# Two attention layers on one core: the normalisation ahead of the feed-forward part moved from VectorE to ScalarE, with a new order of all steps and a new table of banks

### Which function is being tuned?

```python
def _layer(x, wqkv, qs, ksc, wo, lg, lb, w1, b1, w2, b2):
    h = shift_token(x)                       # second half of the channels from the token before
    q, k, v = jnp.split(h @ wqkv, 3, axis=-1)        # 8 heads of 64
    q, k = rotary_xpos(l2norm(q) * qs, l2norm(k) * ksc)
    x = x + local_attention(q, k, v) @ wo            # window of 128, looks one window back
    h = shift_token(x)
    mu, var = h.mean(-1, keepdims=True), h.var(-1, keepdims=True)
    h = (h - mu) / jnp.sqrt(var + 1e-05) * lg + lb   # the normalisation that moves
    a, g = jnp.split(h @ w1 + b1, 2, axis=-1)
    return x + (a * gelu(g)) @ w2 + b2
```

### What was edited?

`norm`, z = (x - mean) * rstd in two instructions of 128x128, leaves DVE and becomes two `activation` calls on ACT with a scale of rstd and a bias of -mean * rstd. The bias is made by two more instructions on POOL in `root_x`, and `root_x` now signals twice. `add_o` waits for the `norm` of the tile before. All four lists of `ORDER_L` and the table `BANK_L` are written anew; only what the lists say below is quoted.

```diff
+            def norm(tile):
+                after(act, done["root_x"], tile, per=2)
+                after(act, filled["z"], tile, back=1)
+                nc.scalar.activation(z[:, 0:P], X[tile.s][:, 0:P], ACT.Identity, scale=rstd[:], bias=offset[:])
+                nc.scalar.activation(z[:, P:D], xs2[:], ACT.Identity, scale=rstd[:], bias=offset[:]).then_inc(done["norm"], 1)
...
-            def norm(tile):
-                after(dve, done["root_x"], tile)
-                after(dve, filled["z"], tile, back=1)
-                V.tensor_scalar(z[:, 0:P], X[tile.s][:, 0:P], meanvar[:, 0:1], rstd[:], ALU.subtract, ALU.mult)
-                V.tensor_scalar(z[:, P:D], xs2[:], meanvar[:, 0:1], rstd[:], ALU.subtract, ALU.mult).then_inc(done["norm"], 1)
...
             def add_o(tile):
+                after(dve, done["norm"], tile, back=1)
                 after(dve, filled["wo"], tile)
...
             def root_x(tile):
                 after(pool, done["stats"], tile, per=3)
                 after(pool, done["norm"], tile, back=1)
+                G.tensor_tensor(offset[:], meanvar[:, 0:1], MINUS[:], ALU.mult)
                 G.tensor_tensor(rstd[:], variance[:], HALF[:], ALU.pow).then_inc(done["root_x"], 1)
+                after(pool, done["root_x"], tile, per=2, ahead=-1)
+                G.tensor_tensor(offset[:], offset[:], rstd[:], ALU.mult).then_inc(done["root_x"], 1)
```

More of the change, by code:

```diff
@@ L64 @@
     "SP": [(0, "load"), (3, "shift"), (3, "late"), (5, "store")],
[L65 to L70, removed]
[1 row of a table removed]
+    "PE": [(5, "widen0"), (5, "widen1"), (3, "project_o"), (2, "turn_p1"), (0, "turn_x"), (2, "turn_p0"), (1, "turn_q"),
+           (0, "project_k"), (5, "narrow"), (4, "turn_z_first"), (1, "ready_score"), (4, "turn_z_last"), (1, "score"),
+           (2, "weigh0"), (2, "weigh1"), (2, "weigh2"), (2, "weigh3"), (0, "project_v"), (4, "widen2"), (0, "turn_k"),
+           (0, "project_q")],
+    "ACT": [(1, "square_q"), (0, "age_k"), (4, "norm"), (5, "gelu"), (0, "keep_x"), (1, "keep_q"), (0, "square_k"),
[2 rows of a table added]
            (2, "keep_p1"), (0, "sum_k"), (0, "rotate_k"), (3, "stats"), (5, "add_f"), (1, "max0"), (1, "max1"), (1, "max2"),
[2 rows of a table removed]
-           (0, "root_k"), (0, "add_k"), (0, "scale_k"), (3, "root_x"), (5, "finish"), (1, "share0"), (1, "share1"),
-           (1, "diagonal0"), (1, "diagonal1")],
[2 rows of a table added]
+           (2, "diagonal3"), (4, "add_b2"), (0, "root_k"), (0, "add_k"), (0, "scale_k"), (3, "root_x"), (5, "finish"),
+           (1, "share0"), (1, "share1"), (1, "share2")],
 }
@@ L236, in adaln_block @@
         ZERO = sb("ZERO", [P, 1])
+        MINUS = sb("MINUS", [P, 1])
         modT = sb("modT", [P, B, 2 * KC])
@@ L270, in adaln_block @@
         moments, meanvar = sb("moments", [P, 2, 6]), sb("meanvar", [P, 2])
-        variance, rstd = sb("variance", [P, 1]), sb("rstd", [P, 1])
+        variance, rstd, offset = sb("variance", [P, 1]), sb("rstd", [P, 1]), sb("offset", [P, 1])
         SHARED = 6144
@@ L318, in adaln_block @@
         ROWS_STORED = 2 * DEPTH + 1
-        NCONST = 7 + 2 * DEPTH
+        NCONST = 8 + 2 * DEPTH
         WM = [rotary_work[:, c * 6 * D:(c + 1) * 6 * D] for c in range(KC)]
@@ L484, in _ @@
             run_tiles(sp, "A", ORDER_A["SP"], {"a_load": a_load, "a_modulation": a_modulation, "a_keep_x1": a_keep_x1, "a_store": a_store}, SEGMENTS_A)
-            places = {step: (d, k) for k, (d, step) in enumerate(ORDER_L["DVE"])}
-            assert places["norm"] < (places["add_o"][0] + 1, places["add_o"][1])
             assert dict((step, d) for d, step in ORDER_L["SP"])["shift"] <= 3
@@ L939, in _ @@
             steps = {"keep_x": keep_x, "square_q": partial(square, 0), "square_k": partial(square, 1), "keep_v": keep_v, "keep_k": keep_k, "age_k": age_k,
-                     "keep_q": keep_q, "keep_o": keep_o, "affine": affine, "gelu": gelu}
+                     "keep_q": keep_q, "keep_o": keep_o, "norm": norm, "affine": affine, "gelu": gelu}
             steps.update({f"exp{b}": partial(probs, b) for b in range(PAIRS)})
@@ L952, in _ @@
             V.memset(HALF[:], -0.5).then_inc(consts_ready, 1)
+            V.memset(MINUS[:], -1.0).then_inc(consts_ready, 1)
             V.memset(zeros, 0.0).then_inc(consts_ready, 1)
@@ L1188, in stats @@
                 after(dve, done["stats"], tile, per=3, ahead=-1)
-                after(dve, done["root_x"], tile, back=1)
+                after(dve, done["root_x"], tile, back=1, per=2)
                 V.tensor_scalar(variance[:], meanvar[:, 1:2], EPS_LN, None, ALU.add).then_inc(done["stats"], 1)
-            def norm(tile):
-                after(dve, done["root_x"], tile)
-                after(dve, filled["z"], tile, back=1)
-                V.tensor_scalar(z[:, 0:P], X[tile.s][:, 0:P], meanvar[:, 0:1], rstd[:], ALU.subtract, ALU.mult)
-                V.tensor_scalar(z[:, P:D], xs2[:], meanvar[:, 0:1], rstd[:], ALU.subtract, ALU.mult).then_inc(done["norm"], 1)
             def gate(m, tile):
@@ L1217, in _ @@
             steps = {"rotate_q": partial(rotate, 0), "rotate_k": partial(rotate, 1), "sum_q": partial(square_sums, 0), "sum_k": partial(square_sums, 1),
-                     "add_o": add_o, "stats": stats, "norm": norm, "add_f": add_f}
+                     "add_o": add_o, "stats": stats, "add_f": add_f}
             steps.update({f"max{b}": partial(rowmax, b) for b in range(PAIRS)})
```

### What did one profiled run look like?

How to read it: one execution, slowest core, us unless ns; L and a number is a source line. 1 busy time by engine, 2 the same in 40 slices (tenths; PEclk the granted TensorE clock), 3 DMA queues, 4 the chain that set the end, 5 groups by cost and what they waited for, 6 DMA issues and landing times.

```text
span 3323.2 us, 84307 instructions
## 1 busy us (share of the span) xinstructions
PE 3176.3 (96%) x25436; PEld 2433.4 (73%) x25436; DVE 2807.2 (84%) x8628; ACT 2068.8 (62%) x5116; POOL 2515.7 (76%) x2636
## 2 busy tenths in 40 slices
PE   5999999789999999999999999999999999999998
PEld 3666666457777777777777777777777777777777
DVE  5999999678888888888888888888888888888885
ACT  3555555346666666666666666666666666666664
POOL 3888888677777776777677777887878787878785
PEclk8999999889999999999999999999999999999999
DMA  6211111100000000000000001111111111111110
GB/s 223 68 45 43 44 44 43 37 15 24 24 24 24 24 24 24 24 24 23 24 24 24 24 25 34 36 37 37 36 37 36 37 38 35 38 35 40 34 42 30
DMA packets 153068, 124.98 MB, mean 38 GB/s; under 512 B 22580, under 2 KB 149032, under 8 KB 152368
## 3 DMA queue, kind: packets, MB, share of 16 engines
q1 hardware_dynamic: 146352, 110.67, 10.9%
q10 hardware_dynamic: 6272, 8.93, 0.9%
HBM read 77.51 MB, written 42.02 MB: 36 GB/s over the span
## 4 chain that ended last, share of the span: by engine, by line
PE 75%; DVE 12%; issue 8%; POOL 2%; ACT 1%; DVEq 1%; DMA 0%; SPq 0%; POOLq 0%; ACTq 0%
PE bank L540 26%; PE bank L736 17%; PE bank L744 10%; PE bank L547 7%; PE bank L709 7%; PE bank L688 5%; DVE shared L1055 2%; DVE a_den L1044 1%; DVE a_den L1042 1%; DVE z L1010 1%; DVE a_moments L999 1%; DVE a_moments L1075 1%; DVE shared L1036 1%; DVE gated L1070 1%; DVEq L362 1%
## 5 line engine op out<-in xcount | busy, mean ns | idle before, releaser
L540 PE MATMUL bank<-WQKV,xT 128*128 128x512 f32 x1536 | 745.9, 609 | 4.9 <-DVE rotary_work L1109 4.4
L1301 POOL TENSOR_TENSOR rnorm<-clamped,HALF 128x8 f32<-128x8 f32 x256 | 420.4, 1642 | 431.0 <-DVE clamped L1126 430.8
L736 PEld LDWEIGHTS bank<-zT,W 128*128 128x128 f32 x5632 | 661.6, 193 | 61.9 <-issue 59.6
L736 PE MATMUL bank<-zT,W 128*128 128x128 f32 x5632 | 673.8, 276 | 1.8 <-ACT zT L919 1.8
L1314 POOL TENSOR_TENSOR shared<-shared,share_of 128x512 f32<-128x512 f32 x512 | 543.6, 1080 | 89.9 <-DVE shared L1161 89.9
L905 ACT ACTIVATE shared<-shared,negmax 128x256 f32<-128x256 f32 x1024 | 507.4, 499 | 25.4 <-DVE negmax L1145 23.8
L540 PEld LDWEIGHTS bank<-WQKV,xT 128*128 128x128 f32 x1536 | 264.4, 192 | 215.3 <-issue 214.5
L1324 POOL TENSOR_TENSOR shared<-shared,IDENT 128x256 f32<-128x256 f32 x512 | 377.5, 757 | 0.0
L1308 POOL TENSOR_TENSOR qk<-qk,rnorm 128x512 f32<-128x512 f32 x256 | 289.1, 1129 | 103.7 <-DVE qk L1116 93.7
L1145 DVE CUSTOM_DVE_ANT_0 shared<-bank,MASK 128x256 f32<-128x256 f32 x1024 | 365.7, 419 | 0.1
L744 PEld LDWEIGHTS bank<-W,shared 128*128 128x128 f32 x1280 | 243.0, 190 | 90.8 <-issue 58.8
(11 more groups left out here) (141 smaller groups left out, 6788.8 us busy)
## 6 DMA issues: line engine op xcount, KB each, us to landing
X<-xl_rows SPq DMA_DIRECT2D x128, 128.0 KB, 2.2
X<-in_x SPq DMA_DIRECT2D x64, 128.0 KB, 2.1
x_tiles<-ax SPq DMA_DIRECT2D x64, 128.0 KB, 1.7
xl_rows<-axl SPq DMA_DIRECT2D x64, 128.0 KB, 1.7
XS<-xl_rows SPq DMA_DIRECT2D x128, 64.0 KB, 2.4
xm_rows<-X SPq DMA_DIRECT2D x128, 64.0 KB, 1.6
xs<-xm_rows SPq DMA_DIRECT2D x128, 64.0 KB, 1.8
xl_rows<-X SPq DMA_DIRECT2D x64, 128.0 KB, 1.7
```

The source lines that it names most:

```text
L540: mm = nc.tensor.matmul(held(tile, key)[:, 0:cols], lhsT[c], rhs[c], start=(c == 0), stop=(c == len(lhsT) - 1))
L736: mm = nc.tensor.matmul(held(tile, key)[:, k * P:(k + 1) * P], W1[:, tile.l, c, at:at + P], zT[:, c], start=(c == 0), stop=(c == KC - 1))
L1301: G.tensor_tensor(rnorm[q][:], clamped[q][:], HALF[:].to_broadcast((P, LH)), ALU.pow).then_inc(done[f"root_{key}"], 1)
```

### What were the times without the change?

| | us |
|---|---|
| median of 3 runs | 3326.53 (3323.44 to 3328.26) |
| the profiled execution | 3325.04 |
| its span, first to last instruction | 3323.2 |
| PE busy | 3176.3 |
| mean granted clock of TensorE | 0.988 of full speed |

### Faster or slower?

The kernel now needs 1.2% less time.

The changed kernel takes 3285.31 us (median of 4 runs, 3284.76 to 3285.79), the kernel before 3324.99 us beside it (4 runs, 3323.24 to 3328.26). The ratio is 0.9881, with an interval from 0.9868 to 0.9893: 39.7 us, or 1.2%, faster. The forecast was 3281 us.

A forecast was written before the change was run, and what follows sets the result against it. PE was taken to bound ordinary slots, with 53.8 us lost in the layers. Steady slots 0, returns 38.8 and first slots 7 sum to 45.8 us saved, giving 3281 us on the median; range 3266 to 3307.

The forecast's parts named there:

- Steady slots 0: Ordinary slots: PE's steps keep their durations and only change places, so the pitch stays 20.13 us, a change of 0.
- The claim of `project_k` on `gate`: Every slot: `project_k` newly needs `gate2`, the tightest input; it holds with 0.25 us to spare.
- rival C: Slower, chance 0.11: `norm` on ACT taking 0.6 us more delays `project_k` behind `gate2` every slot; 3363 us at DVE's price.
- `norm` on ACT 0.87 us: On ACT in each tile: both `norm` instructions take 0.87 us together, bounds 0.6 and 2.1 us.
- The return, -38.8: 12 loop returns: PE stops 1.25 us each, leaving 15.0 of 53.8 us lost; DVE's late `gate` and slow clock go.
- The 12.2 us that the prediction left "with the same places": Rest of the 53.8 us lost in the layers, beyond listed waits of 26.9 and 14.7 us, put at returns and joints.
- One expected sign: DVE at a loop return: its stall at `sum_q` should still show, but shorter than the 4.24 us of before.
- Rival B: Returns, chance 0.17: PE's stop stays 2.24 us with the slow clock, only 14.7 + 7 us are saved; 3305 us.
- `turn_p1` no longer claims the bank of `gate`: Returns and three joints outside the loops: `turn_p1` stops waiting for `gate`, a wait of 14.7 us in 15 times.
- POOL did not begin to stall: POOL's grown loop could begin to stall at returns, up to 3 us late with `share3`; the sum would stay.
- The first slots, -7: Pipeline fill: one wait covers another in three slots and 2.2 us of widening leave slot 4; -7 us, bounds 2 and 9.
- The end "the same length as before": Slot 128 to the end: 61.5 us as before, although 2.2 us of widening move into the last slots; change 0.

The follow-up runs named there:

- e8: After, with two more 128x128 activations in each tile's `norm` on ACT, written to a tile that nothing reads; 3313.75 us.
- e1: Before, with only `norm` moved from DVE to ACT and its offset to POOL, lists and banks otherwise unchanged; 3327.01 us.
- e2: After's lists and banks, with `norm` put back on DVE between its second and third mask copies; 3280.09 us.
- the repeats: Second runs on one chip: e12 (after again) 3284.19 us, and e13 (after with `norm` on DVE again) 3283.59 us.
- e3: After, with PE's `widen0` and `widen1` moved from the head of a slot to the end of the one before, same order; 3302.34 us.
- e7: After, with PE's return put behind `weigh3`, same order of work, other cut; 3338.07 us.
- e4: Before, with PE's `widen0` and `widen1` moved from the end of a slot to the head of the next, same order; 3331.44 us.
- e6: After, with `sum_q` on DVE moved from the head of a slot to the end of the one before; 3330.22 us.
- e12: After, unchanged, run once more beside e13 on the same chip; 3284.19 us.
- e13: After with `norm` back on DVE, the kernel of e2, run again on the same chip as e12; 3283.59 us.
- e9: After, with `widen2` placed ahead of `project_v` on PE; 3284.75 us.
- e10: After, with `widen2` ahead of `project_v` on PE and `norm` back on DVE; 3281.06 us.
- e11: The kernel of e10, with `square_q` on ACT moved from the head of a slot to the end of the one before; 3286.63 us.

### Why was the prediction right, step by step?

The forecast of 3281 us was 4 us low. It stands on a median of before of 3326.53 us, 1.5 over the one measured beside the change; by the spans it took 6.3 us too much (45.8 against 39.5): 2.1 ahead of the first `turn_x`, 4.1 at the end and 1.6 at the returns were missing, and the first slots gave 1.4 more.

- **Steady slots 0**: right, 20.12 us. The claim of `project_k` on `gate` holds, and e8 measures its margin: 0.60 to 0.66 us in the length of `norm`, where rival C put its threshold at 0.6.
- **`norm` on ACT 0.87 us**: right. The source line has a median of 482 ns, and the second starts 0.39 us behind the first:

```profile
L916 ACT ACTIVATE z<-X,offset,rstd x128: 478/482/512, 710.1 to 3257.1; 128x128 f32<-128x128 f32 x128
```

The estimate by the Trainium skill, page "ScalarE: Activation LUTs", was 479 ns, and the trace agrees. Its rule to keep additions and products on VectorE would have made the move dear (rival C); here e1, e2 and the repeats show no price beyond a few us. But the prediction's row against the rule, 1060 ns on DVE, is not DVE's own price: the last section shows that each of these instructions ended with one of POOL's.
- **The return, -38.8**: measured -37.2. An ordinary slot is 20.12 us (160.96 for eight), a little less than the 20.13 of the prediction, so 55.0 us were lost before and 17.8 are now. Of these 14.9 are the 12 stops of PE, from start to start, and 15.0 were forecast. The other 2.9 stand mostly at `turn_q` and `project_k` of the slots behind a return; the forecast had nothing there. The 12.2 us that the prediction left "with the same places" are about half the four slow stretches and half the part of the waits that the list does not count. One expected sign was weaker: DVE's wait ahead of `sum_q` is 4.02 us, hardly shorter than 4.24. But it ends 1.31 us behind the start of `widen0` (1761.04 against 1759.73), where an ordinary slot has 0.83, so DVE is 0.5 us late and not the 1.5 of the reckoning.
- The mechanism is borne out for the cut on PE (16 records of run-ahead, their length now 3.05 us) by e3 and e7, and for DVE's part by e4 and e6. Rival B is out. That `turn_p1` no longer claims the bank of `gate` was not tested alone; the traces show that its waits fell from 14.7 to 0.4 us.
- POOL did not begin to stall (0.3 us from its branch to its first instruction) although its loop has grown. By the Trainium skill, page "Runtime: NRT & Kernel Launch", section "Instruction fetch mechanics", a taken branch stalls when its target lies outside the fetched window. By that POOL's target still lies inside; no run here says where the bound is.
- **The first slots, -7**: -8.4, but the number is in part luck. It is the order here too: from the first L650 row to the first row of widening e1, with the old order, has 90.4 us, as before (90.5), while e2 has 82.3 and after 82.2. The six waits of `turn_p1` behind `turn_q` (5.9 us) are gone as forecast, but other waits grew, and PE is idle for only 1.9 us less in this stretch (22.6 against 24.4). The other 6.5 us are busy time: 2.2 is the widening that left slot 4, and some 4.3 come from the clock, slow for 21.7 us in place of 32.5, which the forecast did not have.
- **The end "the same length as before"**: the term that failed, +4.1. The prediction had seen that 2.2 us of widening move into the last slots, and then took the end as no longer for it. The last slots are full enough for them to show: from slot 128 on PE has 208 records of widening in place of 188, and it is idle for 12.1 us against 11.6. The other 1.5 us are a slow clock in the last product. The last widening and the last product in after, then the last product in after's other trace (e12) and in before:

```profile
3267.77 5.15 PE L735 MATMUL bank<-zT,W 128*128 128x128 f32 x44 [0.99 <-ACT zT L924]
3275.00 3.52 PE L743 MATMUL bank<-W,shared 128*128 128x256 f32 x10 [2.08 <-DVE hid_tail L1208]
```

```profile
3275.65 2.40 PE L743 MATMUL bank<-W,shared 128*128 128x256 f32 x10 [2.08 <-DVE hid_tail L1208]
```

```profile
3316.09 2.40 PE L744 MATMUL bank<-W,shared 128*128 128x256 f32 x10 [1.56 <-DVE hid_tail L1207]
```

The same ten records took 2.40 us in e12, whose end is 63.9 us long: 2.5 over before, about the moved widening and the added idle time. The wait ahead of the product is 2.08 us where before had 1.56, so it is not new. No run changed the end alone. The moved 2.2 us also mean that this part of the first slots' gain was none: it came back at the end.
- **2.1 us ahead of the first `turn_x`**: not forecast. By the first L650 row it is 638.0 in before, 640.1 in after, but 639.2 in the same kernel's other trace (e12) and 638.2 in e13's, so I count it as spread between executions.

### What carries over to other kernels?

Where engines run one program each in a loop, look for a stop of each engine at the return. Here PE, ACT and DVE had one and POOL had none, and what the stops cost was decided by where each list is cut. Put PE's cut behind long matmuls, put the others' cuts where they would idle anyway and never behind a step that waits late, and look that the stops lie beside each other: in a chain (e6) they add. Moving the cut is free to try and was worth up to 53 us here, while moving 272 us of work off an engine that was not waited for was worth nothing. Taking away PE's stop alone brought a loss in e4 and nothing in e9, because the next engine's was still there.

### What did the runs show of the hardware?

- From its branch in phase L to its first instruction PE took 3.4 to 5.2 us, ACT 2.4 to 3.7 us, DVE 2.8 to 4.1 us and POOL 0.3 us, in the traces of all kernels here. PE's longest, over 4.7 us, are in e7, e9, e10 and e11; why is open.
- Mask copies on DVE got slower where `norm` no longer stood between them. The groups of the mask copy and of POOL's share, in after, and of the same mask copy in e2:

```profile
L1167 DVE COPY_PREDICATED shared<-BEYOND,shared 128x256 f32<-128x256 int32 x512 | 404.3, 801 | 0.0
...
L1315 POOL TENSOR_TENSOR shared<-shared,share_of 128x512 f32<-128x512 f32 x512 | 584.8, 1170 | 62.1 <-DVE shared L1167 62.1
```

```profile
L1159 DVE COPY_PREDICATED shared<-BEYOND,shared 128x256 f32<-128x256 int32 x512 | 239.5, 479 | 0.0
```

801 ns against 479 ns for the same instruction; before had 554 ns and 281.7 us. So 122.6 of the 272 us that `norm` gave back to DVE went here, and 20 more to a small operation of 128x8 (L1132, 251 ns against 174), which is as long in e2 and so belongs to the order; some 36 us I did not place. How long a mask copy takes hangs on POOL. In after, the 68 copies that run while POOL stands idle take 430 ns on average, and the 346 that lie wholly beside its work 966 ns (up to 1.2 us in layer 2). POOL's product of the shares takes 1170 ns on average against 1080 in before.

The traces also show of what kind this is. The second instruction of `norm` in e10, where it is on DVE, and the product on POOL beside it:

```profile
1591.43 1.08 DVE L1194 TENSOR_SCALAR z<-xs,meanvar,rstd 128x128 f32<-128x128 f32 x1
```

```profile
1591.39 1.04 POOL L1312 TENSOR_TENSOR shared<-shared,share_of 128x512 f32<-128x512 f32 x1
```

POOL ends at 1592.43 and DVE at 1592.51. In before all 256 instructions of `norm` end 79 to 86 ns behind the end of an instruction of POOL, and in after all 317 mask copies of more than 0.7 us end 301 to 319 ns behind one. So these instructions are held until POOL's is done, and their length is not the length of their own work. The Trainium skill, page "SBUF — State Buffer", section "SBUF: two separate sides", describes a port pair that DVE and GpSimd take in turn as a lock, and these ends agree with it. It also tells why DVE's busy time fell by 93 us and not by 272: a part of the 272 us was waiting for POOL, and now the mask copies wait in `norm`'s place. How long `norm` takes on DVE beside an idle POOL no run here shows.
